# One set of tap buffers, half the scan state in place, and a new order on TensorE and GpSimd

## The diff under test

The tap buffers `later` and the convolution's output `xct` exist once instead of twice. The state has six planes instead of eight: groups 0 and 1 alternate between two, groups 2 and 3 are updated in place, with a further wait for the contraction of the step before. GpSimd adds the first taps ahead of the norm and the skip term. The second tile of a chunk goes through SiLU in the middle of the next tile. On TensorE the second spread goes ahead of the projection, which is cut in two halves, and the gate's second half is cut 1 to 3 blocks around the eighth spread, instead of 2 to 2. VectorE's `expand` moves behind the fifth pair.

```diff
-        later = [[sb(f"later{b}_{s}", [P, 2, BSET, s + TS * TPC]) for s in range(1, TAPS)] for b in range(2)]
+        later = [sb(f"later{s}", [P, 2, BSET, s + TS * TPC]) for s in range(1, TAPS)]
-        xct = [sb(f"xct{p}", [P, KI, P]) for p in range(2)]
+        xct = sb("xct", [P, KI, P])
-        st = [sb(f"st{p}", [P, NG, DI]) for p in range(2)]
+        st = sb("st", [P, 6, DI])
+        def state(t, g):
+            return st[:, 4 * (t % 2) + g, :] if g < 2 else st[:, g, :]
...
-            def project_bcd(U, p, j, c):
+            def project_bcd(half, U, p, j, c):
                 bank, _ = bank_use(f"xp.{j}", c)
-                pe.wait_ge(*vacant(f"xp.{j}", c))
-                for blk in range(KI):
+                if half == 0:
+                    pe.wait_ge(*vacant(f"xp.{j}", c))
+                for blk in range(4 * half, 4 * half + 4):
...
                         turn_xc(1, U, 1 - j, j, c)
-                        project_bcd(U, 1 - j, j, c)
                         spread(T, 1, j, None)
+                        project_bcd(0, U, 1 - j, j, c)
                         input_blocks(f"xrA.{j}", q, 0, f, c)
+                        project_bcd(1, U, 1 - j, j, c)
                         turn_yg(0, T, 1 - j)
...
-                        gate(0, 0, j, c)
-                        gate(0, 1, j, c)
+                        gate(0, 0, KD, j, c)
                         spread(T, 6, j, None)
                         contract(T, 2, j)
-                        gate(1, 0, j, c)
+                        gate(1, 0, 1, j, c)
                         spread(T, 7, j, None)
                         turn_wd(U, j, c)
-                        gate(1, 1, j, c)
+                        gate(1, 1, KD, j, c)
...
             def scale_last(q, f):
-                if not isinstance(f, int) or 4 * f + q >= 2:
-                    act.wait_ge(conv_done, 4 * f + q - 1)
+                if not isinstance(f, int) or 4 * f + q >= 1:
+                    act.wait_ge(conv_done, 4 * f + q)
...
             def scale_taps(name, q, f, c):
+                if not isinstance(f, int) or f > 0:
+                    act.wait_ge(silu_done, 2 * f)
...
-            def silu_tile(p, f, c):
+            def silu_tile(p, f, j, c):
                 act.wait_ge(conv_done, 4 * f + 4)
+                if j is not None:
+                    act.wait_ge(*filled(f"xp.{j}", c))
...
                         copy_yg(1, T)
+                        if j == 1:
+                            silu_tile(1, c + 1, 1, c)
                         scale_taps(f"xrA.{j}", q, f, c)
...
                         if j == 0:
-                            silu_tile(0, f, c)
-                            silu_tile(1, f, c)
+                            silu_tile(0, f, 0, c)
                         silu_gate(1, T, j, c)
...
                         affine(U, 1 - j)
+                        convolve(f"xrA.{j}", q, f, c)
+                        norm(U)
                         skip_term(U, 1 - j, j, c)
-                        norm(U)
                         low_part(U, 1 - j)
-                        convolve(f"xrA.{j}", q, f, c)
                         convolve(f"xrB.{j}", q + 1, f, c)
...
+                if g == 2:
+                    dve.wait_ge(y_done, TS * T + t + Y0)
...
-                nc.vector._custom_dve(ADD_SAT, out=st[t % 2][:, g, :], in0=px[i % 2][:], in1=st[1 - t % 2][:, g, :],
+                nc.vector._custom_dve(ADD_SAT, out=state(t, g), in0=px[i % 2][:], in1=state(t + 1, g),
...
-                            if m == 3:
+                            if m == 4:
                                 expand(U)
-                            if m == 4:
                                 add_residual(T, j, c)
```

More of the change, by code:

```diff
@@ L138, in build @@
         lhc = [sb(f"lhc{p}", [P, NG, TS, BSET]) for p in range(2)]
-        st = [sb(f"st{p}", [P, NG, DI]) for p in range(2)]
-        wx3 = st[1][0:DS, 3, :]
+        st = sb("st", [P, 6, DI])
+        wx3 = dx[0][0:DS, :]
         yt_hi = sb("yt_hi", [P, KI, P], F32R)
@@ L300, in _ @@
             load_gate(0, 0, None)
-            for dst, src in ((st[0][:].rearrange("p a b -> p (a b)").rearrange("p (k x) -> p k x", k=KI), w_out),
+            for dst, src in ((st[:, 0:4, :].rearrange("p a b -> p (a b)").rearrange("p (k x) -> p k x", k=KI), w_out),
                              (grow, g_rows), (brow, b_rows), (drow, d_rows)):
@@ L356, in turn_xc, with gate @@
                 for b in range(4):
-                    mm = nc.tensor.transpose(ps[:, b * P:(b + 1) * P], xct[p][:, 4 * h + b, :], idn[:])
+                    mm = nc.tensor.transpose(ps[:, b * P:(b + 1) * P], xct[:, 4 * h + b, :], idn[:])
                 mm.then_inc(bank_ready[bank], 1)
-            def project_bcd(U, p, j, c):
+            def project_bcd(half, U, p, j, c):
                 bank, _ = bank_use(f"xp.{j}", c)
-                pe.wait_ge(*vacant(f"xp.{j}", c))
-                for blk in range(KI):
-                    mm = nc.tensor.matmul(wb[bank][:, 0:NPROJ], xct[p][:, blk, :], wxg[:, blk, :],
+                if half == 0:
+                    pe.wait_ge(*vacant(f"xp.{j}", c))
+                for blk in range(4 * half, 4 * half + 4):
+                    mm = nc.tensor.matmul(wb[bank][:, 0:NPROJ], xct[:, blk, :], wxg[:, blk, :],
                                           start=(blk == 0), stop=(blk == KI - 1))
-                mm.then_inc(bank_ready[bank], 1)
-            def gate(h, part, j, c):
-                if part == 0:
+                if half == 1:
+                    mm.then_inc(bank_ready[bank], 1)
+            def gate(h, first, end, j, c):
+                if first == 0:
                     pe.wait_ge(*vacant(f"ga{h}.{j}", c))
@@ L374, in gate @@
                 src = xg[:, :, j * P:(j + 1) * P]
-                for kd in (2 * part, 2 * part + 1):
+                for kd in range(first, end):
                     mm = nc.tensor.matmul(wb[bank][:], src[:, kd, :],
                                           win[:, kd, DI + h * HALF:DI + (h + 1) * HALF], start=(kd == 0), stop=(kd == KD - 1))
-                if part == 1:
+                if end == KD:
                     mm.then_inc(bank_ready[bank], 1)
@@ L423, in contract @@
                         mm = nc.tensor.matmul(py[g * BSET:(g + 1) * BSET, h * HALF:(h + 1) * HALF], lhc[p][:, g, t, :],
-                                              st[t % 2][:, g, h * HALF:(h + 1) * HALF],
+                                              state(t, g)[:, h * HALF:(h + 1) * HALF],
                                               start=(t == 0), stop=(t == TS - 1), tile_position=(0, g * BSET))
@@ L455, in _ @@
             for blk in range(KI):
-                nc.tensor.matmul(px[1][:, 0:NPROJ], st[1][:, 0, 0:P], wxg[:, blk, 0:NPROJ], start=(blk == 0), stop=(blk == KI - 1))
+                nc.tensor.matmul(px[1][:, 0:NPROJ], st[:, 4, 0:P], wxg[:, blk, 0:NPROJ], start=(blk == 0), stop=(blk == KI - 1))
             for blk in range(KI):
-                mm = nc.tensor.matmul(px[1][:, HALF:HALF + NPROJ], st[1][:, 1, blk * P:(blk + 1) * P],
-                                      st[1][:, 2, blk * NPROJ:(blk + 1) * NPROJ], start=(blk == 0), stop=(blk == KI - 1))
+                mm = nc.tensor.matmul(px[1][:, HALF:HALF + NPROJ], st[:, 5, blk * P:(blk + 1) * P],
+                                      dx[1][:, blk * NPROJ:(blk + 1) * NPROJ], start=(blk == 0), stop=(blk == KI - 1))
             mm.then_inc(setup_t, 1)
@@ L468, in _ @@
             turn_xc(1, 0, 0, 1, None)
-            project_bcd(0, 0, 1, None)
+            project_bcd(0, 0, 0, 1, None)
+            project_bcd(1, 0, 0, 1, None)
             for part in range(2):
@@ L480, in _ @@
                     nc.tensor.matmul(py[g * BSET:(g + 1) * BSET, h * HALF:(h + 1) * HALF], lhc[1][:, g, 0, :],
-                                     st[1][:, g, h * HALF:(h + 1) * HALF], start=True, stop=False,
+                                     state(1, g)[:, h * HALF:(h + 1) * HALF], start=True, stop=False,
                                      tile_position=(0, g * BSET))
@@ L550, in scale_last @@
                     for tap in range(1, TAPS):
-                        ins = nc.scalar.activation(later[q % 2][tap - 1][:, part, :, 0:tap],
+                        ins = nc.scalar.activation(later[tap - 1][:, part, :, 0:tap],
                                                    last[:, blk, :, TAPS - 1 - tap:],
@@ L566, in scale_taps @@
                     for tap in range(TAPS):
-                        dst = tap0[:, blk, :, :] if tap == 0 else later[q % 2][tap - 1][:, part, :, tap:]
+                        dst = tap0[:, blk, :, :] if tap == 0 else later[tap - 1][:, part, :, tap:]
                         ins = nc.scalar.activation(dst.rearrange("p n (j t) -> p n j t", j=TPC), src[:, part, :, :, :], ACT.Copy,
@@ L570, in scale_taps @@
                 ins.then_inc(bank_free[bank], 1)
-            def silu_tile(p, f, c):
+            def silu_tile(p, f, j, c):
```

(28 more changed lines are left out.)

## The computation

```python
# x (128,128,512): batch, sequence, model; t_emb (128,1024)
xr, gate = split(x @ W_in.T, 2)                 # 1024 each
xr = xr + t_emb[:, None, :]
xc = silu(causal_depthwise_conv4(xr, W_conv) + b_conv)
xn = layernorm(xc) * ln_g + ln_b
Bm, Cm, dt = split(xn @ W_xproj.T, 3)           # 16 each
dt = tanh(dt @ W_dt.T + b_dt) * 0.01
Ad = 1 - dt * tanh(A_log);  Bd = Bm * min(norm(xn), 1)
for s in range(128):                            # state h: (128, 16, 1024)
    h = clip(h * Ad[:, s, :, None] + Bd[:, s, :, None] * xn[:, s, None, :], -10, 10)
    y[:, s] = einsum('bd,bdh->bh', Cm[:, s], h)
out = x + ((y + D * xn) * silu(gate)) @ W_out.T
```

## Baseline

| | |
|---|---|
| median of 3 runs | 5197.11 us (5196.3 to 5200.97) |
| profiled execution | 5196.16 us, span 5194.3 us, granted TensorE clock 0.982 |
| TensorE matmul busy | 5006.9 us, 96% |
| VectorE busy | 3736.2 us, 72% |
| GpSimd busy | 3045.3 us, 59% |
| ScalarE busy | 2516.3 us, 48% |
| one tile, first spread to first spread | 2040.39 - 2001.39 = 39.0 us |

### Profiler output for the unedited kernel

One profiled execution on the slowest core, in us unless ns is written; L12 is line 12 of the kernel. 1 busy time (PEld: TensorE's weight loads), 2 busy tenths in 40 slices (PEclk: granted clock), 3 DMA queues, 4 the chain that ended last, 5 costly groups with the idle time before them and its releaser, 6 DMA issues. The chain is left out here.

```text
span 5194.3 us, 90613 instructions
## 1 busy us (share of the span) xinstructions
PE 5006.9 (96%) x26735; PEld 2817.8 (54%) x26735; DVE 3736.2 (72%) x6206; ACT 2516.3 (48%) x6186; POOL 3045.3 (59%) x2610
## 2 busy tenths in 40 slices
PE   5999999999999999999999999999999999999999
PEld 4555555555555555555555555555555555555555
DVE  3777777777777777777777777777777777777776
ACT  4445445545444554454445445444544454455444
POOL 4556656655565565565555655655665566556555
PEclk8999999999999999999999999999999999999999
DMA  2121121121112111212211121111111111211221
GB/s 96 70 70 62 69 71 59 67 72 63 64 65 70 67 63 70 70 63 69 70 60 63 63 73 67 63 70 70 59 67 67 69 63 63 74 65 63 70 70 60
DMA packets 192028, 348.26 MB, mean 67 GB/s; under 512 B 33280, under 2 KB 100352, under 8 KB 191760
## 3 DMA queue, kind: packets, MB, share of 16 engines
q1 hardware_dynamic: 192016, 348.12, 19.2%
HBM read 111.27 MB, written 33.82 MB: 28 GB/s over the span
## 5 line engine op out<-in xcount | busy, mean ns | idle before, releaser
L871 DVE CUSTOM_DVE_ANT_0 st<-px,st,lim 128x1024 f32<-128x1024 f32 x2048 | 2656.5, 1339 | 930.6 <-issue 869.0
L345 PE MATMUL wb<-xt,win 128*128 128x256 f32 x4192 | 1051.7, 401 | 10.1 <-ACT later L568 10.1
L708 POOL TENSOR_TENSOR nmean<-sums 128x1 f32<-128x1 f32 x129 | 25.1, 194 | 1715.9 <-ACT xn L580 1715.9
L699 POOL TENSOR_TENSOR tap<-tap,later 128x512 f32<-128x512 f32 x786 | 966.2, 1229 | 57.6 <-ACT later L568 16.3
L423 PE MATMUL py<-st,lhc 128*32 128x512 f32 x8208 | 986.9, 598 | 5.3 <-DVE yt_lo L882 4.9
L376 PE MATMUL wb<-win,xg 128*128 128x512 f32 x2048 | 955.5, 599 | 0.0
L345 PEld LDWEIGHTS wb<-xt,win 128*128 128x128 f32 x4192 | 798.2, 198 | 207.5 <-issue 95.3
L409 PE MATMUL px<-stack,cf 32*128 32x512 f32 x4096 | 753.6, 444 | 80.5 <-DVE st L871 78.5
L568 ACT ACTIVATE later<-wb,wc 128x256 f32<-128x256 f32 x1572 | 653.6, 512 | 0.0
L409 PEld LDWEIGHTS px<-stack,cf 32*128 32x128 f32 x4096 | 304.0, 183 | 575.0 <-DVE st L871 292.1
L602 ACT ACTIVATE sg<-wb 128x512 f32<-128x512 f32 x256 | 152.2, 594 | 928.5 <-PE wb L376 928.5
(11 more groups left out here) (96 smaller groups left out, 5560.4 us busy)
## 6 DMA issues: line engine op xcount, KB each, us to landing
stack<-xhi SPq DMA_DIRECT2D x1032, 128.0 KB, 2.0
stack<-xn SPq DMA_DIRECT2D x516, 128.0 KB, 2.0
xt<-in_xT SPq DMA_DIRECT2D x66, 512.0 KB, 3.8
xg<-in_xT SPq DMA_DIRECT2D x129, 256.0 KB, 3.2
res<-in_xtok SPq DMA_DIRECT2D x129, 256.0 KB, 2.6
out<-res SPq DMA_DIRECT2D x129, 256.0 KB, 2.2
win<-in_w_in SPq DMA_DIRECT2D x1, 4096.0 KB, 12.4
st<-in_w_out SPq DMA_DIRECT2D x1, 2048.0 KB, 17.8
```

Of the source, the lines that this page charges most:

```text
L345: mm = nc.tensor.matmul(wb[bank][:, part * CH:(part + 1) * CH], win[:, kd, blk * P:(blk + 1) * P], xt[:, kd, :], start=(kd == 0), stop=(kd ...
L699: nc.gpsimd.tensor_tensor(acc, acc, later[q % 2][tap - 1][:, :, :, 0:n].rearrange("p k n x -> p (k n) x"), ALU.add)\
L871: nc.vector._custom_dve(ADD_SAT, out=st[t % 2][:, g, :], in0=px[i % 2][:], in1=st[1 - t % 2][:, g, :], s0=lim[p][:, 0, col:col + 1], s1=li ...
```

## Measured

The kernel now needs 1.4% more time.

The changed kernel takes 5269.58 us (median of 4 runs, 5266.99 to 5269.92) beside 5196.7 us before: ratio 1.0139, 95% interval 1.0127 to 1.0152, so 72.9 us slower.

The account below looks back on a forecast made before the run. TensorE, 96% busy, was taken to bound the loop. Per tile 0.35 us added less 0.1 us kept gave 0.25 us, over 128 tiles +32 us, less a little at the start: 5226 us, range 5180 to 5250 us.

Parts of the forecast that it names:

- the direction: Whole kernel: slower by over 0.2% given 0.60, within 0.2% 0.18, faster by over 0.2% 0.22.
- GpSimd's later operations: Skip term, low part and norm, with the taps' single buffers, come 1 to 5 us later, off the path: no cost.
- The gate's split: Around the eighth spread: TensorE waits about 0.95 us for VectorE's seventh pair; next tile's first spread some 0.35 us later.
- The second spread ahead of the projection: Fills TensorE's 0.34 us wait per tile at the projection; only about 0.1 us kept, low half of y limiting.
- The start: At the start, a little comes off the +32 us summed over the tiles; no size given.

## Looking back

### Why the prediction was wrong

- **Forecast: 5226 us, 29 us slower; measured 5269.6, 72.9 us slower than before.** The range (to 5250) was missed. The main cause of the measured outcome is one operation that was not in the sum: with VectorE's multiplication by the norm given to GpSimd, and nothing else changed, the kernel took 5201.3 us, 68.3 us less, level with before (ratio 1.0007, interval 0.9997 to 1.0017). Without this loss the change would have been level and not slower, so that the direction came out right was luck.
- **The step that failed:** the forecast put GpSimd's later operations (skip term, low part, norm) off the path at no cost, since their readers stand later still. It also had no term for the move of `expand`. That looked at data alone. VectorE's `expand` first multiplies 16 numbers per partition by the norm and then writes eight masked copies, which TensorE transposes. The multiplication does not read the low part (GpSimd's `low_part`), yet it ends about 31 ns after the end of the GpSimd operation that runs beside it, in all 129 cases (28 to 36 ns; 128 times this is the low part). In the trace before it is the same in 128 of 129 cases (26 to 33 ns), and the one exception is the shortest, 222 ns. Here the reordering and the later place of `expand` put more of the low part, 2.4 us long, over the multiplication: its median went from 565 to 1294 ns. That the low part holds it rests on these ends; moving the low part away was not tried. The trace of this line after the change, with the shortest, the median and the longest duration in ns:

```profile
L826 DVE TENSOR_SCALAR q<-q,nrm x129: 1168/1294/1721, 93.9 to 5231.4; 128x16 f32<-128x16 f32 x129
```

- **It could be read in the trace before.** There the same line, and GpSimd's low part:

```profile
2060.32 0.59 DVE L814 TENSOR_SCALAR q<-q,nrm 128x16 f32<-128x16 f32 x1
```

```profile
2058.52 2.37 POOL L745 TENSOR_TENSOR xn<-xn,xhi 128x1024 f32<-128x1024 f32 x1
```

  2060.32 + 0.59 = 2060.91 and 2058.52 + 2.37 = 2060.89: the 0.59 us were already mostly waiting, on the tail of the same operation. With 1.66 us in front of the masked copies `expand` reaches past the sixth spread. In one tile after the change the copies end at 2029.36 + 1.45 = 2030.81, and the spread at 2029.80 + 0.73 = 2030.53. The transposes of the coefficients then wait (0.42 us in the tiles where a SiLU delays GpSimd's taps as well). VectorE's addition of the residual, and with it the PSUM bank that the gate needs, comes late in both tiles of a chunk. The stretch from the sixth to the seventh spread grows by 0.31 and 0.75 us, 67 us in all.
- The Trainium skill, "SBUF — State Buffer", section "Who interferes with whom", has this rule: of a VectorE instruction in a 2-port mode, which a `tensor_scalar` can enter, and a GpSimd instruction, the one that issues first holds the shared pair of ports for the whole instruction, and the other blocks. The trace agrees: in one tile the multiplication starts behind the low part (2027.66 after 2026.88), and it ends about 31 ns after it. Which mode the multiplication ran in, no run shows. For that mode the Trainium skill's "Vector Engine (DVE) Microarchitecture Reference", section 5.1, asks for SBUF operands whose outermost sizes are both even, or odd and equal. The masked copies, which write one run of 48 numbers as three rows of 16, do not meet that. The trace agrees there too: each of them took 0.25 to 0.27 us, though GpSimd was busy beside every one.
- **The gate's split was sized right.** One block ahead of the eighth spread and three behind were to cost 0.35 us a tile, since TensorE waits ahead of that spread for VectorE's seventh pair. The trace shows that wait (0.81 us) and 0.32 us of cost (3.51 to 3.83 us from the eighth spread to the next first), 41 us in all; split two to two again, the changed kernel took 5224.0 us, 45.5 less, and with the multiplication already on GpSimd 41.1 less.
- **The second spread ahead of the projection: right by the tile, wrong in sum.** Before, TensorE idled 0.34 us a tile ahead of the projection; the second spread was to fill that gap, and only 0.1 us was to be kept, since the first contraction would then wait for the low half of y. That was right: a usual tile gains 0.08 us, and the first contraction waits 0.44 us for the low half of y. But this part alone, in the kernel before, brought 5196.0 (median of 13 runs) to 5152.8 us. The forecast left out that 29 tiles of before lost 1.67 us each, 48 us, with the granted clock at its lower level (0.54 over such a stretch) behind the idle gap and the projection; with the new order no tile does. The first tile of each of the four sets of batch rows, by contrast, loses 2 to 5 us: its second spread waits for VectorE to clear the state, 6.7 us now instead of 4.4, since TensorE comes to it with the projection still to do.
- **The start had the wrong sign.** The forecast took a little off the sum there; instead the loop's first spread comes 15 us later. With one set of tap buffers ScalarE must wait for GpSimd's additions before each next block. Ahead of the loop these waits are 4.6 to 8.1 us long, as here:

```profile
38.53 1.59 ACT L558 ACTIVATE later<-last,wc 128x32 f32<-128x32 f32 x6 [8.09 <-POOL tap L715]
48.52 1.59 ACT L558 ACTIVATE later<-last,wc 128x32 f32<-128x32 f32 x6 [4.60 <-POOL tap L715]
```

  Inside the loop they are 2.6 to 3.0 us, and no wait of TensorE there ends on ScalarE's taps. That they cause the 15 us was read from the trace and not tried by itself.
- **The sum, forecast and traced.** The forecast added 45 us for the gate, took 13 off for the second spread and about 3 at the start. The traces have 41 for the gate, 43 off in the first stretch, 15 more at the start, 8 off between the seventh and the eighth spread, and the 67 that stood at nothing: 72 us in sum.
- **The ladder in sum:** 5196.0 us before, 5152.8 with the new order of spread and projection alone, 5160.2 with all the change but the gate's split and with the multiplication on GpSimd, 5201.3 with the split too (41.1 more), 5269.6 with the multiplication on VectorE (68.3 more). So single buffers, the state in place, the move of the SiLU, GpSimd's order and the place of `expand`, with the multiplication on GpSimd, cost 7.4 us together, the later start included.

### What to carry to other kernels

When VectorE and GpSimd change places in time, look not only at who reads whose data but at which operations come to lie over one another: a small `tensor_scalar` whose end sits a few tens of ns behind the end of a GpSimd operation, in tile after tile, has most likely waited for it, and its shown duration is no cost to be moved as a constant. A gap that is filled ahead of a chain that does not get earlier comes back as a wait at the next reader of that chain. Where TensorE is as busy as here (96%), compare the tiles that are longer than the median too: their number, not the median, held most of the gain of the new order.

### What was not expected of the hardware

A VectorE operation on 16 numbers per partition, of 0.22 us at its shortest, took up to 1.72 us beside an unrelated GpSimd operation, and appears as one long busy instruction, not as idle time. Its end, 26 to 38 ns behind the end of the other in all cases but one of the four profiles with it on VectorE, is the sign of it. And the granted clock of TensorE fell to its lower level for one group of input blocks in 29 tiles of the kernel before, after the transposes, 0.34 us of idle time and the sixteen short matmuls of the projection (48 columns each). The other tiles have the same sequence and no such fall; why these 29 have it stays open. With the spread in that gap and the projection cut in two it fell in no usual tile, although as much time is idle, 0.45 us further on. Whether the cut or the filled gap does it was not tried.
